# A graph network kernel: the relation table made for two node tiles at a time, as 64-row products on the two halves of TensorE's rows

## The chip, the cores and the metric

One core of a Trainium2 chip runs the whole program. The time is that of the device for one execution, in microseconds (us); lower is better.

## The reference

Four graph layers follow one another over 12,500 nodes of 64 features and 212,500 edges, each with a residual sum and a layer norm. The change touches the first layer, a relational convolution that is applied twice:

```python
def rgcn_conv(x, src, dst, edge_type, W, root, bias):   # W: 8 x 64 x 64
    seg = edge_type * N + dst
    sums = segment_sum(x[src], seg, R * N)
    cnt = segment_sum(ones, seg, R * N)
    mean = (sums / maximum(cnt, 1)[:, None]).reshape(R, N, C)
    agg = einsum('rnc,rcd->nd', mean, W)
    return agg + x @ root + bias
```

The second application takes the rectified output of the first. All arithmetic around the change is in 32-bit floats.

## The kernel before

The nodes stand in 104 tiles of 128 (`TILES_P`), a tile's nodes on the 128 partitions and its 64 features side by side; `mem.xs` holds the input, `mem.acc` the running result. The stages of the program (`program`) follow one another, each in a block of its own with a barrier at its end, so no engine starts the next stage before all have ended this one.

For each of the two convolutions, `relation_nodes` (lines 1018 to 1093) multiplies every node by all 8 relation matrices at once and stores the products, 512 floats a node, as `relation_table` in device memory. It also sets `mem.acc` to x @ root + bias. Then a pass over the edges (`relation_pass`, later `gather_pass`) fetches one row of the table for each edge with GpSimd's indirect transfers and sums them by one-hot products.

`relation_nodes` goes over 26 units of 4 tiles (`UNIT`), two units in each turn of a hardware loop. ScalarE copies a unit's columns to `h` (rectified in the second convolution), TensorE transposes each tile of it into `turn_ps` (line 1014, a helper that several stages share), ScalarE copies that to `h_turned`, where the 64 features lie on partitions 0 to 63 and row 64 is ones. Then for each tile TensorE makes the table product (line 1087: 64 rows by 512 columns into one of four `table_ps`) and the root product (line 1088: 65 rows, the ones giving the bias, 64 columns). VectorE copies every `table_ps` to `table` (line 1067) and, once a unit, `root_ps` to `mem.acc` (line 1069). SyncE issues a 1 MB store for each unit (`store_units`, line 1003) and waits until it has landed before it takes the next. Semaphores alone order the engines; nothing is scheduled by a planner. An fp32 product shows in the trace as two weight loads and two matmul records.

`project_nodes` and `sheaf_pass`, of which rows are read below, are other stages; the message pass is `message_pass`.

## Time and profile before

| | |
|---|---|
| median of 3 runs | 18871.2 us (18866.62 to 18882.9) |
| profiled execution, span from first to last instruction | 18867.9 us |
| TensorE matmul busy | 11675.8 us (62%) |
| VectorE / ScalarE / GpSimd busy | 8363.6 / 3081.3 / 11953.7 us |
| device memory read / written | 474.25 / 76.52 MB |

The profiled execution's own time is given by its span alone; it lies 3.3 us under the median of the runs. Busy shares are averages over stages with different limits, so the table says only how large each engine's part is; what a stage waits for is read from the stage. "PE" is TensorE's matmuls, "PEld" its weight loads, "DVE" VectorE, "ACT" ScalarE, "POOL" GpSimd, "SPq" the queue of SyncE.

### The profile page before, as it was taken

What the parts mean: (1) busy time and instruction counts of PE and PEld (TensorE: products, weight loads), DVE (VectorE), ACT (ScalarE), POOL (GpSimd) and SP (SyncE); (2) the same over time, 40 slices, a digit from 0 to 9 for tenths busy, and PEclk for the clock granted to TensorE, in tenths of its full rate; (3) what the DMA queues carried; (4) which work ended last, traced back from release to release, by engine and by line L of the source; (5) the groups of instructions that cost most, each with busy time, mean ns of one, the idle gap of its engine ahead of it and who ended that gap; (6) DMA issues with size and microseconds to landing.
All of it is one profiled execution on the core that took longest, in us unless ns stands there. A gap on an engine that the chain in (4) does not pass through costs nothing. (4 is left out here: it accounts for less than half of the span.)

```text
span 18867.9 us, 262406 instructions
## 1 busy us (share of the span) xinstructions
PE 11675.8 (62%) x52581; PEld 10269.5 (54%) x52582; DVE 8363.6 (44%) x36945; ACT 3081.3 (16%) x8612; POOL 11953.7 (63%) x12452
## 2 busy tenths in 40 slices
PE   3788888633336888874444453333533337989996
PEld 2378887333335777763444333333433335888886
DVE  5444443333333333315666523333233333777877
ACT  0023332000001222220000000000100002555553
POOL 1067776377775777716777657777477772666664
PEclk9999999999998877855555555555555555555555
DMA  0111112111113222211111211112111111111113
GB/s 18 47 34 26 26 26 32 60 26 26 26 26 32 39 39 39 39 8 31 26 26 26 24 25 26 26 26 25 23 26 26 26 26 23 32 32 32 33 32 29
DMA packets 597083, 553.53 MB, mean 29 GB/s; under 512 B 310495, under 2 KB 370824, under 8 KB 596872
## 3 DMA queue, kind: packets, MB, share of 16 engines
q0 software_dynamic: 398224, 441.00, 14.9%
q1 hardware_dynamic: 198650, 110.69, 2.2%
q14 instruction: 194, 1.59, 0.0%
q8 instruction: 15, 0.25, 0.0%
HBM read 474.25 MB, written 76.52 MB: 29 GB/s over the span
## 5 line engine op out<-in xcount | busy, mean ns | idle before, releaser
L482 POOL DMA_INDIRECT gin_rows<-node_table,gin_index_now x5280 | 5013.7, 950 | 2464.3 <-issue 1603.3
L607 PE MATMUL gin_ps<-gin_rows,gin_onehot 128*128 128x64 f32 x10560 | 2599.6, 428 | 3957.4 <-DMA gin_rows<-node_table,gin_index_now 3957.4
L482 POOL DMA_INDIRECT rel_rows<-relation_table,rel_index_now x3524 | 3336.3, 947 | 2248.7 <-ACT rel_index_now L502 1193.8
L607 PEld LDWEIGHTS gin_ps<-gin_rows,gin_onehot 128*128 128x128 f32 x10560 | 2351.3, 328 | 4222.6 <-DMA gin_rows<-node_table,gin_index_now 4222.6
L533 DVE TENSOR_TENSOR acc<-acc,gin_ps 128x64 f32 x5280 | 1136.3, 215 | 3839.1 <-PE gin_ps L607 3838.2
L1543 POOL DMA_INDIRECT sheaf_rows<-sheaf_table,sheaf_index_now x1792 | 1857.4, 1037 | 1229.0 <-ACT sheaf_index_now L1648 680.6
L482 POOL DMA_INDIRECT msgp_rows<-message_table,msgp_index_now x1764 | 1666.8, 945 | 705.2 <-issue 518.7
L533 DVE TENSOR_TENSOR acc<-acc,rel_ps 128x64 f32 x3520 | 767.9, 218 | 2551.5 <-PE rel_ps L607 1483.6
L544 DVE TENSOR_SCALAR gin_onehot<-iota,gin_drel_now,gin_weight_now 128x128 f32<-128x128 f32 x5280 | 1848.2, 361 | 0.2 <-issue 0.2
L607 PE MATMUL rel_ps<-rel_rows,rel_onehot 128*128 128x64 f32 x3520 | 865.0, 427 | 1375.1 <-DMA rel_rows<-relation_table,rel_index_now 1375.1
L607 PEld LDWEIGHTS rel_ps<-rel_rows,rel_onehot 128*128 128x128 f32 x3520 | 783.9, 328 | 1456.2 <-DMA rel_rows<-relation_table,rel_index_now 1271.8
L502 ACT ACTIVATE gin_index_now<-src_i 128x16 int32 x330 | 71.2, 216 | 6503.2 <-PE gin_ps L607 6473.9
L533 DVE TENSOR_TENSOR acc<-acc,msgp_ps 128x64 f32 x1760 | 389.7, 221 | 1531.9 <-PE msgp_ps L913 1521.9
L747 PE MATMUL rel_ps<-rel_rows,rel_onehot 128*128 128x64 f32 x3520 | 867.1, 428 | 319.2 <-ACT rel_rows L766 319.2
L747 PEld LDWEIGHTS rel_ps<-rel_rows,rel_onehot 128*128 128x128 f32 x3520 | 784.4, 328 | 360.8 <-ACT rel_rows L766 360.8
L1694 PEld LDWEIGHTS sheaf_pre_ps<-dst_side,sheaf_turned_hot 128*128 128x128 f32 x3616 | 810.1, 327 | 0.0
L730 PEld LDWEIGHTS rel_pick_ps<-counts,rel_turned_hot 128*128 128x128 f32 x3528 | 806.8, 333 | 0.4 <-issue 0.3
L1694 PE MATMUL sheaf_pre_ps<-dst_side,sheaf_turned_hot 128*128 x3616 | 778.6, 379 | 0.0
L730 PE MATMUL rel_pick_ps<-counts,rel_turned_hot 128*128 x3528 | 756.3, 344 | 0.0
L766 ACT ACTIVATE rel_rows<-rel_rows,rel_norm_now 128x64 f32<-128x64 f32 x1764 | 468.8, 336 | 1538.9 <-DMA rel_rows<-relation_table,rel_index_now 1538.9
L895 PEld LDWEIGHTS msgp_pre_ps<-dst_side,msgp_turned_hot 128*128 128x128 f32 x3528 | 611.8, 244 | 48.2
L544 DVE TENSOR_SCALAR rel_onehot<-iota,rel_drel_now,rel_weight_now 128x128 f32<-128x128 f32 x1760 | 614.7, 360 | 0.0
(329 smaller groups left out, 20666.8 us busy)
## 6 DMA issues: line engine op xcount, KB each, us to landing
gin_rows<-node_table,gin_index_now POOLq DMA_INDIRECT x5280
rel_rows<-relation_table,rel_index_now POOLq DMA_INDIRECT x3524
relation_table<-rel_table SPq DMA_DIRECT2D x52, 1024.0 KB
sheaf_rows<-sheaf_table,sheaf_index_now POOLq DMA_INDIRECT x1808
msgp_features<-in_features SPq DMA_DIRECT2D x1764, 16.0 KB
msgp_rows<-message_table,msgp_index_now POOLq DMA_INDIRECT x1764
node_table<-mlp_staged SPq DMA_DIRECT2D x52, 128.0 KB
sheaf_table<-shf_staged SPq DMA_DIRECT2D x26, 192.0 KB
```

The source lines that it names most:

```text
L482: nc.gpsimd.indirect_dma_start(out=rows[:, slot * width:(slot + 1) * width], out_offset=None, in_=table, in_offset=bass.IndirectOffsetOnAx ...
L502: nc.scalar.activation(index_now[:, half * n:(half + 1) * n], index[:, bass.ds(i * BSTEPS + half * n, n)], ACT.Copy).then_inc(index_ready. ...
L533: nc.vector.tensor_tensor(columns, columns, ps[j % RING][:, u * C:(u + 1) * C], ALU.add).then_inc(added.sem, 1)
L544: ins = nc.vector.tensor_scalar(out, mem.iota[:, :], place, weight, ALU.is_equal, ALU.mult)
L607: ins = nc.tensor.matmul(ps[j % RING][:, u * C:(u + 1) * C], onehot[:, slot, :], rows[:, slot * C:(slot + 1) * C], start=True, stop=True)
L730: ins = nc.tensor.matmul(pick_ps[g % 2][:, u * R:(u + 1) * R], turned_hot[:, g % 2, u, :], mem.counts[:, bass.ds(tiles[u] * R, R)], start= ...
L747: ins = nc.tensor.matmul(ps[j % RING][:, u * C:(u + 1) * C], onehot[:, slot, :], rows[:, slot * C:(slot + 1) * C], start=True, stop=True)
L766: ins = nc.scalar.activation(row, row, ACT.Copy, scale=norm_now[:, g % 2, u:u + 1])
L895: ins = nc.tensor.matmul(out[:, u * C:(u + 1) * C], turned_hot[:, g % 2, u, :], mem.dst_side[:, bass.ds(tiles[u] * C, C)], start=False, st ...
L1543: nc.gpsimd.indirect_dma_start(out=rows[:, slot * TROW:(slot + 1) * TROW], out_offset=None, in_=dram["sheaf_table"], in_offset=bass.Indire ...
L1694: ins = nc.tensor.matmul(pre_ps[:, u * width:(u + 1) * width], turned_hot[:, n % 2, u, :], mem.dst_side[:, bass.ds(tiles[u] * width, width ...
```

## The change

A unit of work is now 8 tiles (`column_units`), in straight-line code. One transpose takes two tiles, 128 columns straight from `mem.xs` or `mem.acc`, and leaves the first tile's features on partitions 0 to 63 and the second's on 64 to 127. ScalarE's copy out of PSUM rectifies where needed. The root product covers both tiles with a block-diagonal 128 x 128 matrix; the bias is added by VectorE from a copy on all partitions. The relation weights lie twice in `w_sb`, on both halves of the partitions, and the table product of the first tile of a pair reads partitions 0 to 63, that of the second 64 to 127, each into a PSUM tile of its own. VectorE copies the first tile's table, ScalarE the second's. The staging for the store has four slots in place of two, and SyncE no longer waits for a store before it issues the next; the copying engines wait for the slot.

```diff
-        w_sb = sb("w", [C, R * C])
-        root_sb = sb("root", [C + 1, C])
-        h = sb("h", [P, 2, UNIT * C])
-        h_turned = sb("h_turned", [C + 1, 2, UNIT * P])
-        table = sb("table", [P, 2, UNIT, R * C])
+        w_sb = sb("w", [P, W])
+        root_sb = sb("root", [P, P])
+        bias_sb = sb("bias", [P, C])
+        h_turned = sb("h_turned", [P, 2, UNIT * P])
+        table = sb("table", [P, 4, UNIT, W])
...
         @block.sync
         def _(sp):
-            load_weights(sp, mem, [(w_sb[:, :], w_all), (root_sb[:, :], root_b)])
-            store_units(sp, mem, table_copied, released, rows, lambda s: table[:, s, :, :], per=UNIT)
+            load_weights(sp, mem, [(w_sb[:, :], w_all), (root_sb[:, :], root),
+                                   (bias_sb[:, :], root_b.to_broadcast([P, C]))])
+            for q, (first, tiles) in enumerate(quads):
+                pairs = (first + tiles) // 2
+                sp.wait_ge(even_copied.sem, even_copied.at(pairs))
+                sp.wait_ge(odd_copied.sem, odd_copied.at(pairs))
+                sp.dma_start(rows[first * P:(first + tiles) * P, :].rearrange("(t p) c -> p t c", p=P),
+                             table[:, q % 4, 0:tiles, :]).then_inc(stored[q % 4].sem, 16)
...
+            def turn(n):
+                first, tiles = units[n]
+                if n >= 2:
+                    pe.wait_ge(copied.sem, copied.at(n - 1))
+                for t in range(0, tiles, 2):
+                    ins = nc.tensor.transpose(turn_ps[n % 2][:, t // 2 * P:(t // 2 + 1) * P],
+                                              source[:, (first + t) * C:(first + t + 2) * C], mem.ident[:, :])
+                ins.then_inc(turned.sem, 1)
...
+                for t in range(0, tiles, 2):
+                    cols = slice(t // 2 * P, (t // 2 + 1) * P)
+                    ins = nc.tensor.matmul(root_ps[n % 2][:, cols], h_turned[:, n % 2, cols], root_sb[:, :], start=True, stop=True)
+                ins.then_inc(rooted.sem, 1)
+                for t in range(0, tiles, 2):
+                    pair = (first + t) // 2
+                    cols = slice(t // 2 * P, (t // 2 + 1) * P)
+                    if pair >= 2:
+
+                        pe.wait_ge(even_copied.sem, even_copied.at(pair - 1))
+                        pe.wait_ge(odd_copied.sem, odd_copied.at(pair - 1))
+                    for a in range(2):
+                        side = slice(a * C, (a + 1) * C)
+                        nc.tensor.matmul(table_ps[2 * (pair % 2) + a][:, :], h_turned[side, n % 2, cols], w_sb[side, :],
+                                         start=True, stop=True).then_inc(made.sem, 1)
...
+                for t in range(1, tiles, 2):
+                    q, place = divmod(first + t, UNIT)
+                    act.wait_ge(made.sem, made.at(first + t + 1))
+                    slot_free(act, q)
+                    nc.scalar.activation(table[:, q % 4, place, :], table_ps[(first + t) % 4][:, :], ACT.Copy).then_inc(odd_copied.sem, 1)
...
+                nc.vector.tensor_tensor(mem.acc[:, columns].rearrange("p (t c) -> p t c", c=C),
+                                        root_ps[n % 2][:, 0:tiles * C].rearrange("p (t c) -> p t c", c=C),
+                                        bc(bias_sb[:, :], 1, tiles), ALU.add).then_inc(acc_set.sem, 1)
```

On TensorE, in the first `relation_nodes`, these instructions stand in a turn of the loop before, for two of its eight tiles (buffer numbers are kept, and the semaphores that a row waits for):

```order
L1014 MATMUL rel1_turn_ps1<-ident,rel1_h 64x128 x3
L1081 REGISTER_ALU
L1086 ISA [waits dve_done2,act_done2]
L1087 MATMUL rel1_table_ps0<-rel1_w,rel1_h_turned 128x512 [waits dve_done3]
L1088 MATMUL rel1_root_ps0<-rel1_root,rel1_h_turned 128x64
L1086 REGISTER_ALU
L1087 MATMUL rel1_table_ps1<-rel1_w,rel1_h_turned 128x512 [waits dve_done3]
L1088 MATMUL rel1_root_ps0<-rel1_root,rel1_h_turned 128x64
```

At the same place these stand now, for four of the eight tiles of a unit; ps0 and ps2 take the tiles on the lower half, ps1 and ps3 those on the upper:

```order
L1085 MATMUL rel1_root_ps1<-rel1_root,rel1_h_turned 128x128 [waits act_done]
L1085 MATMUL rel1_root_ps1<-rel1_root,rel1_h_turned 128x128 x3
L1096 MATMUL rel1_table_ps0<-rel1_w,rel1_h_turned 128x512 [waits act_done2,dve_done2]
L1096 MATMUL rel1_table_ps1<-rel1_w,rel1_h_turned 128x512
L1096 MATMUL rel1_table_ps2<-rel1_w,rel1_h_turned 128x512 [waits act_done2,dve_done2]
L1096 MATMUL rel1_table_ps3<-rel1_w,rel1_h_turned 128x512
```

The root products, which stood between the table products, now stand ahead of all eight of them, and the waits for the copies come once in two tiles.

On the queue of SyncE, the store loop of the first stage before (`store` is the semaphore of a landed store):

```order
L968 DMA rel1_w<-in_rel_w1 64x512
L968 DMA rel1_root<-in_rel_root1 65x64
L1000 UNCONDITIONAL_BRANCH
L1000 ISA
L1003 ISA [waits dve_done3]
L1003 DMA relation_table<-rel1_table 128x4x512
L1004 ISA
L1002 REGISTER_ALU [waits store]
```

and the same place now, with four semaphores for landed stores (`load1` to `load4`):

```order
L1054 UNCONDITIONAL_BRANCH [waits barrier_Pool_Activation_PE_DVE_SP_release]
L968 DMA rel1_w<-in_rel_w1 128x512
L968 DMA rel1_root<-in_rel_root1 128x128
L968 DMA rel1_bias<-in_rel_b1 128x64
L1062 DMA relation_table<-rel1_table 128x4x512 [waits act_done2,dve_done2] x26
L1029 UNCONDITIONAL_BRANCH [waits load3,load4,load2,load1]
```

The wait for the landing is gone from between the stores and stands behind the last one.

## Rows read from the trace of the kernel before

**Rows 1.** The page: TensorE busy and its granted clock, 40 slices of 471.7 us.

```profile
...
PE   3788888633336888874444453333533337989996
...
PEclk9999999999998877855555555555555555555555
...
```

**Rows 2.** Windows: length, PE, PEld, DVE, ACT, POOL busy, clock, DMA share, GB/s.

```profile
...
698.00:993.00 295.00, 294.45 (x519) 119.42 (x517) 82.89 (x130) 39.39 (x62) 0.00 (x0) 1.00 0.24 89
...
3238.50:3535.50 297.00, 295.63 (x520) 119.69 (x520) 82.70 (x130) 22.68 (x50) 0.00 (x0) 1.00 0.23 88
...
```

**Rows 3.** Timeline, the ends of both stages: start us, length us, engine.

```profile
...
697.60 1.89 PE L1014 MATMUL rel_turn_ps<-ident,rel_h 128*64 128x128 f32 x8 [15.88 <-ACT rel_h L1050]
...
991.87 0.69 DVE L1067 COPY rel_table<-rel_table_ps 128x512 f32<-128x512 f32 x1 [1.93 <-PE rel_table_ps L1087]
...
997.69 3.22 DVE L542 TENSOR_SCALAR rel_onehot<-iota,drel 128x128 f32<-128x128 f32 x16 [4.68 <-PEq L1021]
...
3238.44 1.89 PE L1014 MATMUL rel_turn_ps<-ident,rel_h 128*64 128x128 f32 x8 [11.16 <-ACT rel_h L1050]
...
3534.54 0.69 DVE L1067 COPY rel_table<-rel_table_ps 128x512 f32<-128x512 f32 x1 [1.93 <-PE rel_table_ps L1087]
...
```

**Rows 4.** Timeline of a stretch of the first stage, TensorE alone.

```profile
...
946.91 1.91 PE L1014 MATMUL rel_turn_ps<-ident,rel_h 128*64 128x128 f32 x8
...
948.75 2.07 PE L1087 MATMUL rel_table_ps<-rel_w,rel_h_turned 64*128 64x512 f32 x2
...
950.75 0.69 PE L1088 MATMUL rel_root_ps<-rel_root,rel_h_turned 65*128 65x64 f32 x2
...
951.37 2.07 PE L1087 MATMUL rel_table_ps<-rel_w,rel_h_turned 64*128 64x512 f32 x2
...
```

**Rows 5.** Timeline of the message pass, TensorE alone.

```profile
...
6526.10 1.22 PE L890 MATMUL msgp_pre_ps<-msgp_feature_w,msgp_features 128*128 128x256 f32 x2 [1.77 <-DMA msgp_rows<-message_table,msgp_index_now]
...
6537.14 1.06 PE L875 MATMUL msgp_turn_ps<-ident,msgp_onehot 128*128 128x128 f32 x4
6537.99 1.06 PE L890 MATMUL msgp_pre_ps<-msgp_feature_w,msgp_features 128*128 128x256 f32 x2
6538.84 0.92 PE L892 MATMUL msgp_pre_ps<-msgp_rows,ident 128*128 128x256 f32 x2
...
6541.33 0.61 PE L875 MATMUL msgp_turn_ps<-ident,msgp_onehot 128*128 128x128 f32 x4
6541.78 0.60 PE L890 MATMUL msgp_pre_ps<-msgp_feature_w,msgp_features 128*128 128x256 f32 x2
6542.21 0.59 PE L892 MATMUL msgp_pre_ps<-msgp_rows,ident 128*128 128x256 f32 x2
...
```

**Rows 6.** Windows of the message and sheaf passes, same columns as Rows 2.

```profile
...
6532.00:6536.00 4.00, 4.00 (x17) 3.64 (x16) 1.25 (x7) 0.84 (x2) 2.83 (x3) 0.50 0.22 41
...
6540.00:6544.00 4.00, 4.00 (x35) 3.90 (x35) 1.51 (x8) 1.22 (x3) 3.09 (x4) 1.00 0.26 45
...
16000.00:17000.00 1000.00, 900.72 (x4090) 845.65 (x4091) 798.24 (x2410) 506.32 (x1448) 666.30 (x642) 0.51 0.15 32
...
```

**Rows 7.** Line 1087, its records: ns min/median/max, first and last start.

```profile
...
L1087 PE MATMUL rel_table_ps<-rel_w,rel_h_turned x416: 1054/1134/1219, 699.4 to 3533.4; 64*128 64x512 f32 x139
...
```

**Rows 8.** Line 1014, the transposes of two stages, in the same columns.

```profile
...
L1014 PE MATMUL rel_turn_ps<-ident,rel_h x208: 392/421/422, 697.6 to 3513.6; 128*64 128x128 f32 x104
...
L1014 PE MATMUL shf_turn_ps<-ident,shf_h x104: 392/421/422, 15831.2 to 15898.3; 128*64 128x128 f32 x104
...
```

**Rows 9.** Copies out of PSUM: groups in 3245 to 3530 us, and line 758.

```profile
...
L1067 DVE COPY rel_table<-rel_table_ps 128x512 f32<-128x512 f32 x101 | 69.8, 691 | 205.3 <-PE rel_table_ps L1087 205.3
...
L758 ACT ACTIVATE rel_turned_hot<-rel_turn_ps x442: 571/574/598, 999.8 to 3225.2; 128x512 f32<-128x512 f32 x148
...
```

**Rows 10.** Windows around one 1 MB store, same columns as Rows 2.

```profile
...
812.00:815.00 3.00, 3.00 (x7) 1.08 (x6) 0.14 (x1) 2.63 (x4) 0.00 (x0) 1.00 0.90 341
815.00:818.00 3.00, 3.00 (x7) 1.26 (x7) 1.07 (x2) 0.56 (x2) 0.00 (x0) 1.00 0.03 9
...
```

More of the change, by code:

```diff
@@ L1057, in _ @@
+            copy(0)
+            for n, (first, tiles) in enumerate(units):
+                if n + 1 < len(units):
+                    copy(n + 1)
+                for t in range(1, tiles, 2):
[3 more added lines that the diff above has]
+                    nc.scalar.activation(table[:, q % 4, place, :], table_ps[(first + t) % 4][:, :], ACT.Copy).then_inc(odd_copied.sem, 1)
         @block.vector
@@ L1091, in relation_nodes @@
-    weights.passed(32), ones_set.passed(1)
-    units_passed([started, turned, copied, rooted, released, acc_set])
-    units_passed([made, table_copied], UNIT)
+            dve.wait_ge(weights.sem, weights.at(48))
+            for n, (first, tiles) in enumerate(units):
+                dve.wait_ge(rooted.sem, rooted.at(n + 1))
+                columns = slice(first * C, (first + tiles) * C)
+                nc.vector.tensor_tensor(mem.acc[:, columns].rearrange("p (t c) -> p t c", c=C),
+                                        root_ps[n % 2][:, 0:tiles * C].rearrange("p (t c) -> p t c", c=C),
+                                        bc(bias_sb[:, :], 1, tiles), ALU.add).then_inc(acc_set.sem, 1)
+                for t in range(0, tiles, 2):
+                    q, place = divmod(first + t, UNIT)
+                    dve.wait_ge(made.sem, made.at(first + t + 1))
+                    slot_free(dve, q)
+                    nc.vector.tensor_copy(table[:, q % 4, place, :], table_ps[(first + t) % 4][:, :]).then_inc(even_copied.sem, 1)
@@ L1096, in project_nodes @@
+    weights.passed(48), made.passed(TILES_P), even_copied.passed(TILES_P // 2), odd_copied.passed(TILES_P // 2)
+    for signal in (turned, copied, rooted, acc_set):
+        signal.passed(len(units))
+    for q in range(4):
+        stored[q].passed(16 * len(quads[q::4]))
 def project_nodes(nc, mem, dram, tag, table, width, w_all, by_source_degree):
@@ L2194 @@
         "ew": edges(a["edge_weight"], 0), "x": x, "features": features,
-        "rel_w1": a["L0_gnn_W1"].transpose(1, 0, 2).reshape(C, R * C), "rel_root1": rows(a["L0_gnn_root1"], a["L0_gnn_b1"]),
-        "rel_w2": a["L0_gnn_W2"].transpose(1, 0, 2).reshape(C, R * C), "rel_root2": rows(a["L0_gnn_root2"], a["L0_gnn_b2"]),
         "msg_w": np.concatenate([rows(w1[:, :C].T, zeros), rows(w1[:, C:2 * C].T, a["L1_gnn_b1"])], 1),
@@ L2202 @@
     }
+    for n in "12":
+        w = a[f"L0_gnn_W{n}"].transpose(1, 0, 2).reshape(C, R * C)
+        root = np.zeros((2 * C, 2 * C), np.float32)
+        root[:C, :C] = a[f"L0_gnn_root{n}"]
+        root[C:, C:] = a[f"L0_gnn_root{n}"]
+        given[f"rel_w{n}"] = np.concatenate([w, w], 0)
+        given[f"rel_root{n}"] = root
+        given[f"rel_b{n}"] = a[f"L0_gnn_b{n}"][None]
     for n in "123":
```

87 lines of the change are left out of this document (39 added, 48 removed).

## The prediction

> **What bounds the kernel now.** I read the views from wide to narrow. The page gives the span and the clock that each slice was granted [rows 1]. The kernel runs its stages one after another, each behind a barrier, and `relation_nodes` runs twice. The busy time of two stretches says what limits it [rows 2]: in 698 to 993 us TensorE has 294.45 of 295 us busy, in 3238.5 to 3535.5 it has 295.63 of 297, while VectorE has 83, ScalarE 39 or 23, and the DMA engines move at a quarter of their share. So these 592 us, 3.1% of the span, belong to TensorE, and what its queue loses or gains there is lost or gained by the kernel. The ends are fixed [rows 3]: first matmul at 697.60, last table copy at 991.87 (ends 992.56), 295.0 us; 3238.44 to 3535.23 in the second, 296.8 us. Behind both comes one store and the barrier.
>
> The order of time shows what a tile costs [rows 4]. A table product (two records, since an fp32 matmul runs as two) starts at 948.75, its root product at 950.75, the next table product at 951.37: 2.00 + 0.62 = 2.62 us a tile. Eight transposes add some 1.8 us for eight tiles. 295.0 / 13 = 22.7 us for eight tiles, in 13 such cycles per stage.
>
> How much of this is streaming? The message pass shows records of known width packed against each other at two speeds [rows 5]. Slow: four 128-column transposes from 6537.14 to 6537.99, 0.21 us each; two 256-column records to 6538.84, 0.43 each. Fast: 6541.33, 6541.78, 6542.21, so 0.11 and 0.21. The granted clock beside them is 0.50 and 1.00 [rows 6], that is 1.2 and 2.4 GHz. A 512-column record therefore streams 0.85 us slow and 0.43 fast. Two slow ones are 1.71 of the table product's 2.00, so about 0.30 lies around them: its records take 1054 to 1219 ns [rows 7], and I read the 0.16 between them as a weight load ahead of the first record that hides behind nothing; the load ahead of the second hides. The root product streams 2 x 0.11 in 0.62, leaving 0.40. These 0.70 us appear where the engine goes from 64 rows to 65 and back, and are paid for each tile.
>
> A trap: the page grants these stages 9 tenths or more of the clock [rows 1, 2]. But the same transpose of line 1014 takes 421 ns here and 421 ns at 15831 us [rows 8], in a slice that the page grants 5 tenths [rows 1]. By duration, both relation stages run at 1.2 GHz. I go by durations.
>
> **The change, part by part** (per cycle of 8 tiles).
> - *Transposes*: 4 of 128 columns in place of 8, and no staging copy on ScalarE ahead of them. 4 x 0.21 = 0.85 us (fast: 4 x 0.11 = 0.45).
> - *Root*: 4 products over all 128 rows, two records of 128 columns each, for 8 of 64 columns. 8 x 0.21 = 1.70 (fast 0.85).
> - *Changes of the row span*: two per cycle in place of 16, 0.70 us together (fast about 0.5).
> - *Table*: 16 records of 512 columns, as before, but alternating in pairs between rows 0-63 and 64-127. No row of this trace shows both halves at work, so I bound it. One end: no overlap, 16 x 0.85 = 13.65. Other end: the second record of the lower tile streams with the first of the upper, and the upper's second with the next lower's first; records of one half stay in order, so 16 records take 9 stream times, 7.7 slow or 3.85 fast. I take the overlap, because the two halves share neither rows of weights nor a PSUM tile, and nothing in the order of instructions forces them apart.
> - *Copies out of PSUM*: VectorE 4 x 0.69 [rows 9] plus a 512-column addition of about 0.7, 3.5 us; ScalarE 4 x 0.57 to 0.69 plus one turned copy [rows 7, 9], at most 3.5 us. Both fit in any cycle below. Their latency shows once: pair p waits for both copies of pair p-2. Upper tile finished 3 streams after the pair began, record tail 0.2 (1054 ns against 0.85), copy 0.6, about 0.1 to start and signal: 3 x 0.43 + 0.9 = 2.2 us against 4 x 0.43 = 1.7, so 0.45 us per fast cycle, none per slow one.
> - *Stores*: still 26 of 1 MB, now without waiting for each to land. One takes (0.90 + 0.03) x 3 = 2.8 us of all 16 DMA engines [rows 10]: 5.6 us a cycle, a floor of 73 us a stage.
> - *Ends*: 128 KB more of weights and a third load, at most 1 us a stage, partly beside the table load of ScalarE; the last store may queue behind its predecessor, 1.5 us. I take 5 us for both stages.
> - Fewer register operations for waits in the later passes, beside engines that stream or wait: nothing; if the cover were gone, a few ns each.
>
> Cycles: no overlap, slow: 13.65 + 1.70 + 0.85 + 0.70 = **16.9** (220 us a stage). Overlap, slow: 7.7 + 0.25 of loads between pairs + 3.25 = **11.2** (146). Overlap, fast: 3.85 + 0.45 + 0.15 + 0.5 + 0.85 + 0.45 = **6.3** (82), just above the stores' 5.6.
>
> **Which clock?** In the message pass the speed rose while TensorE streamed on all 128 rows without a break, and had fallen where it waited 1.77 us for rows from memory [rows 5]. The relation stage before the change is as unbroken, but its table streams use half the rows. The sheaf pass, busy 900.72 of 1000 us, stays at 0.51 [rows 6] on all rows, with many 64-column products that are shorter than their weight loads. With overlap the new cycle keeps all rows streaming with 512- and 128-column records nearly throughout, and is most like the message pass. I take the fast level, with two cycles per stage still slow: 82 + 10 + 1 = 93 us.
>
> Sum: saved 295.0 + 296.8 - 2 x 93 = 406, less 5, is 401 us. 18867.9 - 401 = 18467 us of span; the median of the runs, 18871.2, lies 3.3 above the profiled span, so **18470 us**.
>
> The Trainium skill bears on two places. *TensorE: Matmul & The Clock Gate*, Part 3, says that matmuls on different row groups run concurrently while all start and end in program order; four tiles of 32 rows measured 3.07x. If a doubling is the square root of that, 1.75x, a pair's four fast records take an estimated 0.98 us, 3.9 a cycle, as in my sum; no run shows it yet. *TensorEngine Tiling (Array Packing)*, PSUM Bottleneck, warns that tiling speeds up TensorE but not the copying out of PSUM. If that decided, the cycle could not fall below the copying engines' 3.5 us; the rows put TensorE's 6.3 above it, so only the latency term of 0.45 is left of it.
>
> **Rivals.**
> 1. *Overlap, but 1.2 GHz throughout.* For it: every node stage of this trace runs slow. Against: none of them streams on all rows. 592 - 2 x 147 - 5 = 293 saved: 18578.
> 2. *No overlap: the change does not do what it says.* For it: fp32 records come in pairs with a load between them, and no row shows two at once. Slow: 592 - 2 x 221 - 5 = 145 saved, 18726. A variant of it reaches the fast level, since the gaps are gone (about 9 us a cycle, 117 a stage): 18520.
> 3. *Slower: every step from one half to the other drains the array*, as the step from 64 to 65 rows does. Eight such steps a cycle; it would be slower only above (22.7 - 16.9) / 8 = 0.72 us each, and by over 0.2% above 0.9. The dearest step seen is 0.40: 20.1 us a cycle, 18810. So this needs a step twice as dear as any row has.
> 4. *The stores bind*: 26 in a row, 73 + 5 us a stage, 18440. The DMA rate of a burst would have to hold for 73 us; if it sank by a fifth, the stage takes 95.
>
> **How the numbers follow.** Overlap and fast, rival 4 with it, 0.52; overlap and slow 0.18; no overlap slow 0.16, fast 0.07; drains or something unseen 0.07, half of it no gain. A difference of 0.2% (38 us) is about what a measurement of this kernel tells from none. Faster 0.94, same 0.03, slower 0.03. The range goes from the stores' floor to past the no-overlap case, since leaving that out would leave out over 0.2: 18435 to 18735. The likeliest case alone is 18440 to 18500.
>
> **What would show it.** Overlap: an upper tile's first record starting within 0.1 us of the lower's second; else 0.85 (or 0.43) apart. Clock: four transposes in 0.45 us instead of 0.85. Steps of row span: a gap before the first table record of each cycle only. Stores: 2.8 us each, the next behind it. Wrong would make me above all records of the two halves that take turns, a clock that stays down, or a message pass whose clock rises and falls otherwise than before.

## The result, and the profile after

The changed kernel takes 18392.33 us (median of 4 runs, 18389.33 to 18396.23), the kernel before 18874.98 us beside it (18866.62 to 18882.90): a ratio of 0.9744, 95% interval 0.973 to 0.9758. The forecast was 18470, range 18435 to 18735: the direction and most of the size came, but the time lies 43 us below the range. The profiled spans are 18867.9 and 18387.5 us, 480.4 apart. By the starts of the stages:

| us | before | after | saved |
|---|---|---|---|
| first relation stage, first transpose to the next stage's first instruction | 300.1 | 81.0 | 219.1 |
| second | 301.9 | 81.7 | 220.2 |
| sheaf pass, first to last product into its sums | 2788.2 | 2744.5 | 43.7 |
| all the rest | | | -2.6 |

So the stages gave 439 us where 401 were forecast, and a pass that the change does not touch gave 44.

The page after, the counterpart of [rows 1] (TensorE, its granted clock, DMA; 40 slices):

```profile
PE   3688886333348888754444533334433337999996
...
PEclk9855555555557777655555555555555555555555
DMA  0211114111122222201111211112111121111114
```

Timeline of TensorE in the first stage, the counterpart of [rows 3, 4] (start us, length us, records):

```profile
696.20 1.97 PE L1074 MATMUL rel_turn_ps<-ident,xs 128*128 128x128 f32 x8 [14.98 <-DMA rel_bias<-in_rel_b]
698.00 1.77 PE L1085 MATMUL rel_root_ps<-rel_root,rel_h_turned 128*128 128x128 f32 x8
699.70 3.93 PE L1096 MATMUL rel_table_ps<-rel_w,rel_h_turned 64*128 64x512 f32 x16
...
705.04 3.93 PE L1096 MATMUL rel_table_ps<-rel_w,rel_h_turned 64*128 64x512 f32 x16
708.90 0.66 PE L1074 MATMUL rel_turn_ps<-ident,xs 128*128 128x128 f32 x4
709.40 1.06 PE L1085 MATMUL rel_root_ps<-rel_root,rel_h_turned 128*128 128x128 f32 x8
710.38 3.93 PE L1096 MATMUL rel_table_ps<-rel_w,rel_h_turned 64*128 64x512 f32 x16
```

A cycle (eight tiles) is 710.38 - 705.04 = 5.34 us, against 22.7. Sixteen table records take 3.86 of it, transposes 0.50, roots 0.98. The single records show why: the lower and the upper tile's start together, first with first and second with second, 7 ns apart in 128 of the 208 pairs of records and 35 to 37 ns in 78. Sixteen records are so eight steps of one 512-column stream, 0.43 us each at 2.4 GHz, 3.4 us together; the other 0.4 us are waits for the copies. In the first stage the clock is high from the first table record on. In the second it rose 1.6 us into the table records, and the first sixteen of them took 4.64 us.

Line 1096, the counterpart of [rows 7] (ns min/median/max; then what ended the idle time of its loads, and who waited):

```profile
L1096 PE MATMUL rel_table_ps<-rel_w,rel_h_turned x416: 589/589/1219, 699.7 to 3090.0; 64*128 64x512 f32 x139
its engine sat idle before it (us, times) until:
  DVE rel_table L1140: 33.4, 52
```

(The first of these lines belongs to the matmuls, the others to their weight loads.) The wait for the copies is there and small: the loads sat idle for 33.4 us over both stages, in part while earlier streams were still running. Windows of the first stage, the counterpart of [rows 2, 10] (length, busy PE, PEld, DVE, ACT, POOL, clock, DMA share, GB/s), and the next stage's first instruction:

```profile
710.00:760.00 50.00, 50.00 (x265) 25.32 (x263) 32.22 (x47) 27.25 (x47) 0.00 (x0) 1.00 1.03 379
760.00:768.00 8.00, 7.32 (x35) 2.98 (x32) 5.81 (x9) 4.42 (x8) 0.00 (x0) 1.00 1.03 381
768.00:774.00 6.00, 0.00 (x0) 0.00 (x0) 0.02 (x1) 0.00 (x0) 0.00 (x0) 0.75 1.04 383
...
777.23 0.88 DVE L542 TENSOR_SCALAR rel_onehot<-iota,drel 128x128 f32<-128x128 f32 x4 [9.21 <-PEq L1029]
```

TensorE and the copies are through at 768.0. The DMA engines, which have no free time from 710 at the latest, work for six more microseconds. The stores now end the stage.

The sheaf pass: 2000 us of it before and after in windows, counterpart of the last of [rows 6].

```profile
16000.00:18000.00 2000.00, 1803.02 (x8191) 1692.71 (x8192) 1599.35 (x4821) 1015.29 (x2902) 1333.40 (x1285) 0.51 0.15 32
```

```profile
15563.00:17563.00 2000.00, 1830.30 (x8331) 1720.09 (x8331) 1626.70 (x4890) 1031.21 (x2950) 1341.19 (x1309) 0.51 0.15 33
```

The clock is the same and the DMA rate nearly so, but more instructions pass in the same time (8191 and 8331 matmul records). A turn of the loop takes 99.95 us before and 97.69 after (medians); there are 28 turns.

### The profile page after: what moved, and what is told of

It reads as the page before. It is cut to its first block and busy times, and to the rows that moved or that the text cites. A ratio compares the mean times of both kernels' runs of the same rounds, so it can differ in the third digit from the quotient of the medians.

```text
span 18387.5 us, 259883 instructions
## 1 busy us (share of the span) xinstructions
PE 11213.3 (61%) x52269; PEld 10089.8 (55%) x52270; DVE 8295.9 (45%) x36813; ACT 3095.2 (17%) x8626; POOL 11937.9 (65%) x12452
```

## The experiments

The `before` that ran beside them had medians of 18875.5 to 18908.9 us; ratios are to it. Stage times run from the first transpose to the end of the last table copy, for the first stage; the second agrees within 2.5 us, and the 32 transposes of the two warm runs (6.6 us) stand ahead of it. "Table record" is the median length of one record of a table product: 589 to 693 ns at 2.4 GHz, 1057 to 1138 ns at 1.2 GHz. "Sheaf turn" is the median time of a turn of the sheaf pass's loop. The last three columns come from the one profiled execution of each kernel, which lay up to 39 us off the median of its runs (b_wide).

| run | us | ratio (95%) | stage | table record, ns | sheaf turn |
|---|---|---|---|---|---|
| before | | | 295.0 | 1134 | 99.95 |
| changed | 18392.3 | 0.9744 (0.973, 0.9758) | 71.8 | 589 | 97.69 |
| a_lower | 18469.5 | 0.9784 (0.9768, 0.9801) | 114.1 | 589 | 97.55 |
| a_storewait | 18478.8 | 0.9786 (0.977, 0.9803) | 105.0 | 589 | 98.49 |
| a_halfstore | 18402.5 | 0.9744 (0.9728, 0.976) | 72.5 | 589 | 98.57 |
| a_rootpair | 18405.4 | 0.9751 (0.9735, 0.9767) | 84.6 | 693 | 97.54 |
| b_grouped | 18794.3 | 0.9958 (0.9941, 0.9975) | 255.7 | 1057 | 99.82 |
| b_row64 | 18789.1 | 0.9949 (0.9933, 0.9966) | 248.8 | 1110 | 100.08 |
| b_wide | 18750.0 | 0.9929 (0.9913, 0.9946) | 227.4 | 1057 | 99.42 |
| a_lower64 | 18721.3 | 0.9914 (0.9898, 0.9931) | 237.9 | 1110 | 97.61 |
| a_lower128 | 18836.0 | 0.9963 (0.9949, 0.9977) | 283.9 | 1138 | 97.67 |
| a_lowroot | 18686.8 | 0.9894 (0.9878, 0.9911) | 217.3 | 1057 | 98.56 |
| b_warm | 18889.1 | 1.0002 (0.9993, 1.0012) | 290.1 | 1057 | 99.99 |
| b_wide_warm | 18559.9 | 0.9827 (0.981, 0.9843) | 122.6 | 589 | 100.18 |
| b_dve28 | 18842.4 | 0.9981 (0.9972, 0.9991) | 295.0 | 1134 | 98.57 |
| a_dve100 | 18447.6 | 0.9771 (0.9755, 0.9787) | 73.0 | 589 | 99.98 |
| a_dve28 | 18475.7 | 0.9771 (0.9754, 0.9787) | 72.1 | 589 | 100.12 |
| a_dve78 | 18464.0 | 0.9764 (0.9748, 0.978) | 72.8 | 589 | 99.47 |
| a_short | 18391.8 | 0.9743 (0.9727, 0.976) | 72.6 | 589 | 98.32 |
| a_short58 | 18449.0 | 0.9774 (0.9757, 0.979) | 72.1 | 589 | 100.32 |

### The stores and the overlap

**a_lower.** Both tiles of a pair read the lower half:

```diff
-                        side = slice(a * C, (a + 1) * C)
+                        side = slice(0, C)
```

> The changed kernel, but the table products of both tiles of a pair read partitions 0 to 63, so the second one's table holds the first tile's products (that part of the output is not computed). Same number and size of instructions, no use of the upper half. Theory O (the gain is the two halves at work together and the clock that follows): records take turns; slow clock, 16.9 us a cycle, 220 us a stage, about 2 x 140 us more than the changed kernel, 18670. Theory G (the clock rises because the gaps for changes of row span are gone, not because all rows work): fast clock, about 8.7 us a cycle, 2 x 40 us more, 18470. Theory N (the order of instructions and the unblocked stores brought the gain, not the halves): within 10 us of 18392.

The records took turns, at the high clock, with 8.54 us a cycle and the DMA engines no longer full. These are the numbers of theory G, but not its reason: a_lowroot, below, has fewer steps of the row span than this run and stays at 1.2 GHz. The window from 720 to 800 us:

```profile
720.00:800.00 80.00, 80.00 (x261) 39.76 (x260) 32.20 (x48) 27.96 (x47) 0.00 (x0) 1.00 0.65 242
```

So of the 220 us a stage, the two halves at once gave 114.1 - 71.8 = 42 us up to the last copy and 119.5 - 81.0 = 38.5 up to the next stage. The rest is the clock, the wider products, the gaps and the stores that no longer wait; no run here splits it into all of these.

**a_storewait.** SyncE waits for each store before the next, as before:

```diff
+                sp.wait_ge(stored[q % 4].sem, stored[q % 4].at(16 * (q // 4 + 1)))
```

> The changed kernel, but SyncE waits after each 1 MB store until it has landed, as before the change. In the trace of before a store's packets begin 0.9 us after its issue and end 3.8 us after it. Theory S (the stores now set the pace, 379 GB/s without a break): a store a quad every 4.3 to 4.7 us in place of 2.7, so 26 of them take 112 to 122 us a stage in place of 78, and the whole 70 to 90 us more, 18462 to 18482. Rival (TensorE sets the pace at 5.34 us for 8 tiles and the stores hide): less than 15 us more.

The next stage began 122.1 us after the first transpose in place of 81.0, 41 us later a stage, with a DMA share of 0.65:

```profile
710.00:800.00 90.00, 65.72 (x310) 31.46 (x307) 35.86 (x55) 29.39 (x54) 0.00 (x0) 0.93 0.65 244
```

TensorE was busy for 65.72 of these 90 us and waited for the rest; its granted clock, 1.00 on average in the changed kernel, was 0.93. **a_halfstore** cuts the second stage's stores to half (the other half of its table is left out):

```diff
+                part = tiles if tag == "rel1" else tiles // 2
```

> The changed kernel with the stores of the second relation stage cut to half (two of each four tiles; the other half of the table keeps the rows of the first stage). Theory S (the stores set the pace of the stage and its end): the first stage stays at 72 us with the next stage 81 us after the first matmul; in the second the DMA share falls to about 0.5, the copies end after 13 x 5.34 + 3 = 72 us or less, and the next stage begins 3 to 5 us after the last copy, 75 to 77 us after the first matmul, so 5 to 6 us are saved. Rival (TensorE and the copies run at the stores' pace by waiting for slots): the stage itself also shortens, to 65 us or less. Rival (the stores are beside the path): nothing changes, 81.7 us.

There the last copy ended 72.6 us after the first transpose (72.8 in the changed kernel), and the next stage began at 76.1 in place of 81.7. In the second stage's windows TensorE is as busy as in the first and the DMA share is half:

```profile
3040.00:3090.00 50.00, 50.00 (x264) 24.95 (x260) 32.54 (x48) 27.84 (x47) 0.00 (x0) 1.00 0.52 197
```

So TensorE and the copies need their 72 us by themselves, and the stores' 26 x 2.77 = 72 us, begun some 6 us after the first transpose, add 5.6 us at the end. The two are that close. The kernel's total did not show it, since its sheaf pass took 17 us more; see below.

### The clock

The forecast took the high level because "the new cycle keeps all rows streaming". a_lower contradicts it as it stands: half of the rows stream for five sixths of its time (7.13 of 8.54 us), at 2.4 GHz. What brought it up, and what holds it?

**b_grouped** and **a_rootpair** move the root products, behind the four tables of a unit in the kernel before, and behind each pair in the changed one (there VectorE's bias addition moves behind its copies with them). b_grouped:

```diff
-                        ins = nc.tensor.matmul(root_ps[s][:, t * C:(t + 1) * C], turned_t, root_sb[:, :], start=True, stop=True)
+                    for t in range(UNIT):
+                        ins = nc.tensor.matmul(root_ps[s][:, t * C:(t + 1) * C], h_turned[:, s, t * P:(t + 1) * P], root_sb[:, :],
+                                               start=True, stop=True)
```

> The kernel before with one thing moved: in each unit of four tiles the four root products stand behind the four table products instead of between them. Same instructions, same rows, no pairing, store loop as before. The row span now changes twice per four tiles instead of eight times, so the 0.70 us of a tile's two changes is paid once in four tiles. Theory L (the engine stays at 1.2 GHz in the stage before because its streams are broken at every tile; with long unbroken runs of 512-column records it rises, whatever rows they use): the table records fall from about 1054 to about 600 ns, a cycle of eight tiles from 22.7 to about 9.5 to 11 us, a stage from 295 to 125 to 145 us, the kernel to about 18560 to 18600. Rival M (the level in the stage before has another cause, and it rises only with the transposes over 128 columns, the root products on all rows or the straight-line code of the change): the clock stays down, only the gaps go, 22.7 - 6 x 0.70 = 18.5 us a cycle, 240 us a stage, the kernel about 18765. The sheaf pass keeps its place in the instruction stream of VectorE and its 2788 us under both.

> The changed kernel with the root product of a pair put right behind the pair's two table products, instead of all four root products of a unit ahead of the tables; VectorE adds the bias behind its copies. TensorE steps from the halves to all rows and back once in two tiles: eight changes of the row span in a cycle of eight tiles instead of two. Theory L (breaks in the streaming keep or bring the clock down): the level falls to 1.2 GHz in part or throughout, the table records go to about 1 us, the cycle to 10 to 12 us and the stage to 130 to 155, the kernel about 18500 to 18550. Rival M (the clock does not care for the breaks): 5.34 + 3 x 0.35 = 6.4 us a cycle at the high clock, 83 us of copies in a stage and 88 with the stores behind it, the kernel at most 20 us above the changed one.

Both came out as rival M had it: the loop with few breaks stayed at 1.2 GHz (255.7 us, where the sum gave 240), and the changed kernel broken at every pair stayed at 2.4 GHz (84.6 us; next stage after 91.5). Breaks alone are not the cause.

**b_row64, b_wide, a_lower64, a_lower128, a_lowroot** change the root products, and each leaves out what its expectation says. The lines are shortened to the operands that matter:

```diff
 b_row64
-  turned_t, root_sb[:, :]
+  turned_t[0:C, :], root_sb[0:C, :]
 b_wide, behind the four tables
+  ins = nc.tensor.matmul(root_ps[s][:, 0:UNIT * C], h_turned[0:C, s, 0:P], bc(root_sb[0:C, :], 1, UNIT), ...)
 a_lower64, behind each table product
+  ins = nc.tensor.matmul(root_ps[n % 2][:, at], h_turned[side, n % 2, cols], root_sb[side, 0:C], ...)
 a_lower128, at the same place
+  ins = nc.tensor.matmul(root_ps[n % 2][:, at], h_turned[:, n % 2, cols], root_sb[:, a * C:(a + 1) * C], ...)
 a_lowroot, ahead of the tables as in a_lower
-  h_turned[:, n % 2, cols], root_sb[:, :]
+  h_turned[0:C, n % 2, cols], root_sb[0:C, :]
```

> The kernel before with one thing changed: the root product reads rows 0 to 63, as the table products do, and not also row 64. It leaves out the bias of the two relation layers. Order, count and widths of the instructions stay. If the 0.70 us around a tile's two products come from the step between 64 and 65 rows, they shrink to about 0.3 or less: 2.62 - 0.4 = 2.2 us a tile, 19.5 us a cycle, 253 us a stage, the kernel about 18790; moving the roots behind the tables had given 255.7. If they come from the short products themselves (64 columns, shorter than the load of their weights), the stage stays at 290 or more. Theory R (row 64, the fifth block of rows, is what keeps the engine at 1.2 GHz here): the level rises, and the stage falls to 130 to 160 us, kernel about 18550 to 18600. Theory N (the short 64-column products or the narrow transposes keep it down): it stays at 1.2 GHz.

> The kernel before with the four root products of a unit, of 64 columns each, replaced by one product over rows 0 to 63 with 256 columns, behind the four table products. It leaves out the bias and computes the root product of three tiles in four wrongly (it takes the first tile's), but streams the same number of columns. What is left of the stage is transposes of 64 rows' worth of stationary columns, loop instructions, and streams of 512 and 256 columns over half of the rows. Theory N1 (short root products kept the clock at 1.2 GHz): the level rises and the stage falls to 115 to 135 us, the kernel to about 18550. Theory N2 (the share of rows that the streams use, or the transposes, or the loop): it stays slow, at 8 x 1.87 + 2.5 + 1.8 + 0.5 = 19.2 us a cycle or less, 235 to 250 us a stage, the kernel about 18760 to 18785.

> The run with all table products on rows 0 to 63 (114 us a stage, at 2.4 GHz), with the root products made as before the change: one for each tile, rows 0 to 63, 64 columns, between the table products, in place of four over all rows with 128 columns. It leaves out the table and the root product of every second tile's own nodes. The only work of TensorE over all rows is then the transposes of two tiles at once. Theory N1 (short 64-column products between the tables hold the clock down): it falls to 1.2 GHz, and the stage takes 215 to 250 us, kernel about 18700. Theory F (what raises it is work over all rows: the root products, with the transposes behind them): the same fall. Theory T (the clock rises with the wide transposes or the straight-line code alone): it stays at 2.4 GHz, a tile costs 0.89 + 0.3 us, the cycle 9.5 to 10.5, the stage 125 to 138 us, kernel about 18490 to 18510. Taken with the runs on the kernel before: if those rise without the short products and this one falls with them, it is N1; if those stay slow and this one falls, it is F; if this one stays fast, it is T.

> The last run (tables on rows 0 to 63, one 64-column root product between every two table products, 238 us a stage at 1.2 GHz) with one thing changed: the root products read all 128 rows, half of the block-diagonal matrix each, so they have the same count, order and 64 columns. Still left out: the table of every second tile. The engine steps between 64 and 128 rows sixteen times in a cycle. Theory F (work over all rows is what lets the clock rise): 2.4 GHz, the cycle 9.5 to 12 us, a stage 125 to 155, the kernel about 18490 to 18540. Theory N1 (short products between the tables hold it down): 1.2 GHz, and with the dearer steps 250 to 300 us a stage, the kernel 18720 to 18800.

> The run with all tables on rows 0 to 63 (114 us a stage at 2.4 GHz) with one thing changed: the four root products of a unit, ahead of the tables as there, read rows 0 to 63 in place of all 128, with 128 columns as before. It leaves out the tables and the root products of every second tile. Only the transposes then use all rows. Against that run it differs in the rows of the roots alone: same order, counts and widths, and fewer steps between row spans. If the rows of the roots decide: 1.2 GHz, about 17.5 us a cycle, 225 to 235 us a stage, kernel about 18690. If the breaks and short products decided in the runs with 64-column roots: it stays at 2.4 GHz, 8.2 to 8.6 us a cycle, 110 to 114 us a stage, kernel about 18460.

All five stayed at 1.2 GHz. b_row64 shows that the step from 64 to 65 rows cost 295.0 - 248.8 = 46 us a stage, 0.44 us a tile; a_lower128, which steps between 64 and 128 rows at every tile, takes 2.62 us a tile as the kernel before did. b_wide has no short product and few breaks, and stays at 1.2 GHz: so short products alone are not the cause either. Theory F (work over all rows lets the clock rise) fell in its plain form with a_lower128, which has root products over all rows, short ones between the tables, and stays at 1.2 GHz. a_lowroot and a_lower are the sharpest pair, since they differ in the rows of the root products alone. Timeline of TensorE at the start of the stage, a_lower:

```profile
696.96 1.97 PE L1074 MATMUL rel_turn_ps<-ident,xs 128*128 128x128 f32 x8 [14.90 <-DMA rel_bias<-in_rel_b]
698.76 2.07 PE L1085 MATMUL rel_root_ps<-rel_root,rel_h_turned 128*128 128x128 f32 x8
700.77 7.58 PE L1096 MATMUL rel_table_ps<-rel_w,rel_h_turned 64*128 64x512 f32 x16
```

and a_lowroot:

```profile
696.45 1.97 PE L1074 MATMUL rel_turn_ps<-ident,xs 128*128 128x128 f32 x8 [14.93 <-DMA rel_bias<-in_rel_b]
698.35 2.07 PE L1085 MATMUL rel_root_ps<-rel_root,rel_h_turned 64*128 64x128 f32 x8
700.22 13.86 PE L1096 MATMUL rel_table_ps<-rel_w,rel_h_turned 64*128 64x512 f32 x16
```

Sixteen table records take 7.58 us behind root products over all rows, and 13.86 behind the same products over half of them. The column of the granted clock does not show this: the windows of both kernels print 1.00 there, as the relation stage before did [rows 2]; the durations do.

**b_warm** and **b_wide_warm** then put an unbroken piece of work over all rows ahead of the old loops:

```diff
+            for t in range(32):
+                nc.tensor.transpose(root_ps[t % 2][:, 0:P], source[:, 0:2 * C], mem.ident[:, :])
             with pe.Fori(0, UNITS // 2) as i:
```

> The kernel before with 32 transposes of 128 x 128 in a row on TensorE ahead of the loop of each relation stage, their results not used; the loop is as before. Theory H (the clock rises behind an unbroken stretch over all rows, as the transposes and roots at the start of the changed stage are, and then stays up while the engine has work, whatever rows the streams use): 32 x 0.21 = 6.8 us at most for the transposes, and then the loop runs at 2.4 GHz: table product and root 2.62 down to about 1.5 us a tile, 13 us a cycle, 170 us a stage, the kernel about 18620 to 18650. Rival K (the level follows what the engine does now, and this loop of half-row products broken at every tile does not hold it): it falls back, the stage is 300 us, the kernel about 12 us slower than before.

> The same 32 transposes ahead of the loop of the kernel whose stage ran 227 us at 1.2 GHz, with four table products of 512 columns in a row and one wide root product over 64 rows (bias left out, root product of three tiles in four not computed). Its loop has the fewest breaks. Theory H: 2.4 GHz in the loop, about 9.5 us a cycle, 125 to 135 us a stage, kernel about 18550. Rival K1 (breaks decide what is held): this one stays up where the loop of before falls back. Rival K2 (the rows of the running work decide): both fall back, 234 us a stage and the kernel about 18760.

Timeline of TensorE in b_warm:

```profile
696.32 6.63 PE L1078 MATMUL rel_root_ps<-ident,xs 128*128 128x128 f32 x32 [14.36 <-DMA rel_root<-in_rel_root]
702.78 1.04 PE L1014 MATMUL rel_turn_ps<-ident,rel_h 128*64 128x128 f32 x8
704.15 1.12 PE L1089 MATMUL rel_table_ps<-rel_w,rel_h_turned 64*128 64x512 f32 x2 [0.33 <-ACT rel_h_turned L1055]
705.20 0.43 PE L1090 MATMUL rel_root_ps<-rel_root,rel_h_turned 65*128 65x64 f32 x2
...
708.40 1.31 PE L1089 MATMUL rel_table_ps<-rel_w,rel_h_turned 64*128 64x512 f32 x2
709.64 0.69 PE L1090 MATMUL rel_root_ps<-rel_root,rel_h_turned 65*128 65x64 f32 x2
710.26 2.07 PE L1089 MATMUL rel_table_ps<-rel_w,rel_h_turned 64*128 64x512 f32 x2
```

The clock came up, the old loop ran at (708.40 - 704.15) / 3 = 1.42 us a tile in place of 2.62, and in the fourth tile it fell back for good; the window behind it has the clock at 0.50:

```profile
712.00:720.00 8.00, 8.00 (x13) 2.99 (x12) 2.08 (x3) 0.00 (x0) 0.00 (x0) 0.50 0.30 113
```

The stage got 5 us shorter, and the transposes ahead of it took 6.6. In b_wide_warm, timeline of TensorE:

```profile
701.72 1.04 PE L1014 MATMUL rel_turn_ps<-ident,rel_h 128*64 128x128 f32 x8
703.08 3.69 PE L1089 MATMUL rel_table_ps<-rel_w,rel_h_turned 64*128 64x512 f32 x8 [0.33 <-ACT rel_h_turned L1055]
706.61 0.59 PE L1090 MATMUL rel_root_ps<-rel_root,rel_h_turned 64*128 64x256 f32 x2
707.04 3.59 PE L1089 MATMUL rel_table_ps<-rel_w,rel_h_turned 64*128 64x512 f32 x8
```

the loop with few breaks kept the level to the end of the stage: 122.6 us where b_wide took 227.4. That is rival K1. So the runs show two things about this stage. First, what came ahead of the rise: in every kernel whose clock rose, all rows were at work without a break from the first transpose on (more transposes, root products over 128 rows, or table products on both halves as in a_rootpair; in a_lower's first stage the rise then came 0.9 us into the tables). In every kernel that stayed at 1.2 GHz, products on half of the rows followed the first transposes. Second, what kept the level: it stayed over loops of half-row tables that follow each other with one wide product between (a_lower, b_wide_warm, both with transposes over all rows in each cycle), and fell in the loop broken at every tile by a short product and a step to row 65 and back. What exactly of that breaking counts (the gap, the short product, the fifth block of rows) stays open, as does whether a_lower128's loop would hold a level it was given.

### The sheaf pass

VectorE's loop there has 518 instructions, register instructions among them. The DMA records of the trace show six fetches of 8 KB of instructions in each turn, before and after, and some 20 in all the passes ahead of it; and VectorE sits idle for 2.7 to 3.0 us at the loop's branch. I take 8 KB as 128 instructions. The change adds 156 instructions to VectorE's stream ahead of it, so the loop starts 28 past a multiple of 128, where it started at 0. Short signals (`sem_inc`) on VectorE ahead of the pass, 28, 58, 78 or 100 of them, move the start and nothing else:

```diff
+            for _ in range(28):
+                dve.sem_inc(mem.sems["waited"].sem, 1)
```

> The kernel before, with 28 added semaphore increments on VectorE's queue just ahead of the sheaf pass (156 more instructions stand ahead of that pass on VectorE after the change, and 156 is 28 more than a multiple of 128, the number of 64-byte instructions in one 8 KB fetch). Nothing else differs. Theory P (place of the code): the sheaf pass gained its 44 us because VectorE's loop, which is fetched anew in every turn, now starts at another place of an 8 KB block; then this kernel's sheaf pass shortens by 35 to 50 us and the whole runs in about 18832 us. Theory A (addresses of the tables in device memory, moved by the larger weight inputs) and theory C (a phase or clock carried over from the earlier stages) say that nothing changes but 1 us of fillers: 18875 to 18880.

> The changed kernel with 100 added semaphore increments on VectorE just ahead of the sheaf pass, which with the 156 of the change makes 256, so that the loop stands in its 8 KB blocks as before the change. Theory P: the sheaf pass goes back to its length of before, about 44 us more, plus 3 us of fillers: 18440. Theories A and C: 18392 plus 3, 18395.

28 signals on the kernel before made its pass 2751.1 us, 37 less, and the kernel 38 us shorter than the one that ran beside it (18842.4 against 18880.6). 100 on the changed one, back to a start of 0, made its pass 2796.6, 52 more. The relation stages stayed within 1.5 us in both. The last four of the six fetches move with the start: 12, 36, 59 and 85 us behind the branch at a start of 28, and 16, 41, 63 and 91 at a start of 0, in a_dve100 as in the kernel before. So the place of VectorE's loop is the cause, not addresses or something carried over from earlier stages. Part of what is late in a turn is seen in VectorE's waits over a stretch of 2200 us, 22 turns (engine, line waited for: us in total, times, longest), before:

```profile
DVE sheaf_cols L1797 <- ACT sheaf_par L1609: 274.6, 74, 6.9
...
DVE sheaf_cols L1797 <- issue: 45.3, 14, 3.4
```

and after:

```profile
DVE sheaf_cols L1850 <- ACT sheaf_par L1662: 263.8, 79, 6.3
...
DVE sheaf_cols L1850 <- issue: 35.1, 11, 3.4
```

"issue" is idle time that no semaphore explains, here behind the loop's branch. The two together are 1.3 us a turn less, of the 2.3 us that a turn got shorter; how the fetches cause the rest is not shown. I then tried to use it: **a_dve28** (start 56), **a_dve78** (start 106), and **a_short** and **a_short58**, with a loop of 510 instructions, starts 26 and 84:

```diff
-                nc.vector.tensor_tensor(small[:, 0, :], p2, p0, ALU.mult).then_inc(*link.next())
-                nc.vector.tensor_tensor(small[:, 1, :], p2, p5, ALU.mult).then_inc(*link.next())
+                nc.vector.tensor_tensor(small[:, 0:2, :], bc(p2, 1, 2), par[:, s % 2, 0:6:5, :], ALU.mult).then_inc(*link.next())
...
-                dve.wait_ge(message_ready.sem, message_ready.at(GB * (s + 1)) + SB * GB * i)
-                dve.sem_inc(batch_read.sem, 1)
```

> The changed kernel with two small edits in the sheaf pass on VectorE: two multiplications by the same parameter become one instruction, and the signal that a batch is read goes out with the last half's first addition, with the separate signal and its wait gone. Its loop body has 510 instructions in place of 518, and starts 26 past a multiple of 128 in VectorE's stream (28 before this edit). Theory P1 (a body of up to 512 instructions stays in the engine's instruction memory wherever it starts; PE's body of 454 in this pass is not fetched again): the fetches of instructions inside the pass fall from about 158 packets to a few, the 2.8 us at the loop's branch go, the body falls from 97.7 to about 94 us and the pass from 2744 to about 2640 to 2670: kernel about 18290 to 18320. Theory P2 (the memory is filled in pieces of 128 from fixed borders, and 510 instructions from place 26 still touch five pieces): the fetches stay, only the removed instructions count, 0 to 1.5 us a body, kernel 18345 to 18395.

> As the run with the body of 510 instructions, but with 58 short signals on VectorE ahead of the sheaf pass, so that the loop starts 84 past a multiple of 128 in the stream. The arrivals of the pieces in the traces (16, 41.5, 64.5 and 91 us after the branch when the start is 0, five earlier when it is 28) can be read as borders of pieces some 83 instructions behind a start of 0, that is 1 to 2 instructions ahead of a start of 84. Under P2 this loop then lies within four pieces and is kept: no fetches in the pass, body about 94 us, kernel 18290 to 18320. Under P1 it is kept as without the signals. Under the third reading (a loop of this size is fetched again wherever it lies) both runs have their six pieces a body, and this one stands between or beside 97.7 and 100 us a body.

> The changed kernel with 28 short signals on VectorE ahead of the sheaf pass: its loop of 518 instructions starts 56 past a multiple of 128 in the stream (28 without them). Known so far: start 0: 99.8 to 100 us a body, 26 to 28: 97.6 to 98.6, 84 (510 instructions): 100.3. If the place acts through where the fetches of 8 KB fall among the waits of the loop, 56 lies between: 98 to 100 us a body, the kernel 18395 to 18450. A place better than 28 would show at 97 or less and 18375 or less.

> The changed kernel with 78 such signals: the loop starts 106 past a multiple of 128. If the time of a body falls with distance behind the worst place (0 and 84 are both bad), it is bad too: 99.5 to 100.5 us, kernel about 18440 to 18460. If 84 was bad only with the shorter body, it lies near 98.

None beat the changed kernel. A start of 56 was as bad as one of 0, where something between was expected. At 510 instructions the fetches and the idle branch stayed: P1 fell with a_short and P2 with a_short58, which left the third reading, a fetch in every turn wherever the loop lies. How short the loop has to be is open. The start 28 or 26 gave 97.5 to 98.6 us a turn in ten kernels, all other starts 99.4 to 100.3. Within the good place there is a second spread, 97.5 to 97.7 against 98.3 to 98.6, up to 20 us in all, of which I don't know the cause.

## Why the prediction was wrong

- **Where the miss lies**: the profiled span is 18387.5 us, 79 under the forecast span of 18467. 44 of them are in the sheaf pass and 38 in the two relation stages, less 3 elsewhere. With the sheaf pass unchanged the time would have been 18436, inside the range by 1 us; with the stages as forecast it would have been 18426, still below it.
- **What bounds**: right. TensorE's queue set both stages before, and 439 of the 480 us came from these two stages.
- **"Fewer register operations for waits in the later passes"**, taken at nothing, failed, and is the step that put the time outside. It asked what instructions cost where they stand, and not what else their number moves. 44 us came in the sheaf pass, and b_dve28 and a_dve100 show 37 and 52 us there from the place of VectorE's loop alone.
- **Table: "16 records take 9 stream times"**, 3.85 us with 0.45 for the copies, 0.15 between pairs and 0.5 for steps of the row span: 4.95 forecast, 3.86 measured. This is the other mis-sized term. The overlap was right in kind and too small in size: the halves run in lock-step, eight stream times, 3.4 us. Of the rest only some 0.4 is left, the wait for the copies, as forecast; the loads between pairs and the steps of the row span add nothing that shows. The cycle is 5.34 for 6.3, 12.5 us a stage.
- **"These 0.70 us appear where the engine goes from 64 rows to 65 and back"**: b_row64 shows 0.44 of them to be that step. 0.26 stayed without it.
- **"two cycles per stage still slow"**, 10 us: the clock was up with the first table record in the first stage, 1.6 us later in the second. Right in level, but the reason was incomplete: in these runs work over all rows came ahead of every rise, and a_lower and b_wide_warm kept the level with tables on half of them.
- **Stores** (rival 4 with the forecast): 2.8 us each forecast, 2.77 measured, at 379 GB/s for 64 us without a break. Its 73 + 5 us a stage stood in the text; measured are 81 from the first transpose to the next stage. In the kernel before, that was 5 more than the stage, so 76 is the number to set beside 78. The main sum needed this term as soon as the cycle could fall below 5.6.
- **Drains at steps of the row span** (rival 3) and **no overlap** (rival 2): neither came. a_lower is what no overlap looks like at the high clock, 114 us for the forecast's 117.

Summed a stage: cycle 12.5, slow cycles 10 less 1 left at the start, ends 2.5 that did not come, less 4.1 for the stores' longer tail: about 20, measured 19 over the forecast saving.

The Trainium skill, *TensorE: Matmul & The Clock Gate*, Part 3, gave an estimated 0.98 us for a pair's four fast records; the trace shows 3.86 / 4 = 0.97 with the waits for copies in it. That the two numbers meet is in part luck: two steps of 0.43 are 0.86, and the waits make up the rest. Its rule that matmuls on different row groups run at the same time and start in program order agrees too: the upper tile's records start 7 or 36 ns behind the lower's.

## What to carry to other kernels

When one engine's time in a stage shrinks, price every other engine and queue of the stage too, and take the largest: here TensorE's 72 us and the stores' 72 + 6 lay 6 us apart. Before taking a clock level, look at what the engine does at the start of the stage and whether its loop is broken at every step; 32 transposes ahead of a loop are a test that costs 7 us. They nearly halved the stage of b_wide_warm, and gained nothing in b_warm. And when a change alters the number of instructions of an engine, a long loop further on may change by tens of microseconds without any of its work having changed; 28 signals that do nothing tell that apart.

## What the runs showed of the hardware

- Two fp32 products on rows 0 to 63 and 64 to 127 run in lock-step: both tiles' records are 589 ns long and start 7 ns (in a third of the pairs about 36 ns) apart, for twice the work of one.
- TensorE's level depended on what came before: the same loop took 227.4 us a stage without, and 122.6 us with, 6.6 us of transposes over all rows ahead of it. Another loop, broken at every tile, lost the level in its fourth tile (b_warm).
- The granted clock is printed as 1.00 in stages whose records are twice as long as at 2.4 GHz, until the first change is recorded; in b_warm, after the fall, it reads 0.50 for records of the same length.
- A step between 64 and 65 rows cost 0.44 us a tile at 1.2 GHz (b_row64).
- A loop of 518 instructions on VectorE, and one of 510, is fetched again every turn in six pieces of 8 KB, with 2.7 to 3.0 us idle at the branch (518), and its start in the stream changed a turn of 100 us by up to 2.5.
- 26 stores of 1 MB issued without waiting moved at 379 GB/s, 2.77 us each; with a wait for each landing, 244 GB/s (a_storewait).
